# Softmax shares and a row of numbers as PSUM operands in a graph layer's edge loop

## The diff under test

The loads of the 15 words that hold the accumulators' numbers stand earlier, ahead of the cast of `srcx`. Each block of shares is multiplied once more, into the PSUM banks that held the softmax totals, and the items of the 79 groups take their shares from there; the nine repeated items still take them from `p_c` in SBUF. The row of numbers 0 to 127 is copied into PSUM behind the totals, and `places` in the loop reads it there; the two calls before the loop still read `iota_row`.

```diff
             link(v.tensor_copy(wword_i[:, :], wword[:, :]))
+            words = [v.value_load(wword_i[0:1, n:n + 1], min_val=0, max_val=1 << 24) for n in range(NWORD)]
             v.tensor_copy(srcx[:, 0:NM], ecol[:, 0, 0:NM])
...
-            def places(m):
+            def places(m, numbers=iota_row[:, :]):
 
                 c0, c1 = SB * m, min(SB * m + SB, NCX)
                 v.tensor_tensor(S[:, c0 % (2 * SB):c0 % (2 * SB) + c1 - c0, :],
-                                iota_row[:, :].unsqueeze(1).to_broadcast([P, c1 - c0, P]),
+                                numbers.unsqueeze(1).to_broadcast([P, c1 - c0, P]),
                                 dloc[:, c0:c1].unsqueeze(2).to_broadcast([P, c1 - c0, P]), ALU.is_equal)
...
-            totals = ps[:, 4:7, :].rearrange("p b n -> p (b n)")[:, 0:EB].rearrange("p (b c h) -> p c b h", b=CB, c=CC)
+            of_totals = ps[:, 4:7, :].rearrange("p b n -> p (b n)")
+            totals = of_totals[:, 0:EB].rearrange("p (b c h) -> p c b h", b=CB, c=CC)
+            iota_ps = of_totals[:, EB:EB + P]
+            v.tensor_copy(iota_ps, iota_row[:, :])
...
                 link(v.reciprocal(r, totals[:, c0:c1, :, :]))
+                v.tensor_tensor(totals[:, c0:c1, :, :], w, r, ALU.mult)
                 link(v.tensor_tensor(w, w, r, ALU.mult))
                 v.nop().then_inc(s("p_done"), 1)
 
             share(0)
-
-            words = [v.value_load(wword_i[0:1, n:n + 1], min_val=0, max_val=1 << 24) for n in range(NWORD)]
...
-                    places(i // 2)
+                    places(i // 2, iota_ps)
...
-                v.tensor_tensor(rows, rows, p_c[:, 2 * i:2 * i + 2, 0:HV].unsqueeze(3).to_broadcast([P, 2, HV, HD]), ALU.mult
+                if i < NG:
+                    c, b = 2 * i // CB, 2 * i % CB
+                    w = totals[:, c, b:b + 2, 0:HV]
+                else:
+                    w = p_c[:, 2 * i:2 * i + 2, 0:HV]
+                v.tensor_tensor(rows, rows, w.unsqueeze(3).to_broadcast([P, 2, HV, HD]), ALU.mult
                                 ).then_inc(s("dve_msg"), 1)
```

## What the kernel has to compute

```python
e = leaky_relu(e_src + e_dst, 0.2) * (1.0 + et_emb[edge_type]) * edge_weight[:, None]
e_max = zeros((n, h_)).at[dst].max(e)
e = exp(e - e_max[dst])
e_sum = zeros((n, h_)).at[dst].add(e)
alpha = e / (e_sum[dst] + 1e-10)
msg = h_src * alpha[:, :, None]                      # h_src = h[src], 8 heads of 64
out = zeros((n, h_, d_)).at[dst].add(msg).reshape(n, h_ * d_)
...
x = x + layernorm(out + x)                           # then the expert layer on layernorm(x)
```

## Where the time went without the edit

| | |
|---|---|
| median of 3 runs | 836.96 us (834.93 to 842.23) |
| profiled execution | 837.45 us, its span 835.6 us |
| busy over the span | TensorE 638.0 us, VectorE 497.8 us, GpSimd 307.3 us, ScalarE 233.2 us |
| the item multiplication on VectorE (`ring`, `nxb`, `xT`) | 37 of 1289 ns, 25 of 956 ns, 21 of 954 ns |
| the gathers on GpSimd (`ring`, `nxb`, `xT`) | 74 of 1211 ns, 50 of 1172 ns, 42 of 1135 ns |
| the addition to an accumulator on VectorE | 88 of 684 ns |

### Its profile

One profiled execution on the slowest core, in us unless ns is written; L12 is line 12 of the kernel. 1 busy time (PEld: TensorE's weight loads), 2 busy tenths in 40 slices (PEclk: granted clock), 3 DMA queues, 4 the chain that ended last, 5 costly groups with the idle time before them and its releaser, 6 DMA issues.

```text
span 835.6 us, 9476 instructions
## 1 busy us (share of the span) xinstructions
PE 638.0 (76%) x3122; PEld 301.1 (36%) x3122; DVE 497.8 (60%) x925; ACT 233.2 (28%) x555; POOL 307.3 (37%) x290
## 2 busy tenths in 40 slices
PE   2879997226999766676327999999999998898740
PEld 2646665122333222232117654433333332232210
DVE  1978888756999767766888674533333322232206
ACT  1354565024543333343236412110111111111100
POOL 1000001777888777777733002211222221212110
PEclk9989999557999999989755899999999999999975
DMA  8305653768588666786152003898999999999418
GB/s 242 98 8 158 172 169 99 180 173 257 166 288 306 181 184 184 220 302 182 55 226 89 38 1 133 333 347 322 404 409 407 413 413 413 413 407 383 145 55 315
DMA packets 69137, 194.02 MB, mean 232 GB/s; under 512 B 15495, under 2 KB 16625, under 8 KB 69090
## 3 DMA queue, kind: packets, MB, share of 16 engines
q1 hardware_dynamic: 37172, 99.80, 33.1%
q0 software_dynamic: 19440, 56.41, 22.0%
q10 hardware_dynamic: 12478, 37.23, 11.5%
HBM read 184.04 MB, written 16.58 MB: 240 GB/s over the span
## 4 chain that ended last, share of the span: by engine, by line
PE 40%; DMA 18%; POOL 18%; DVE 12%; issue 8%; ACT 2%; ACTq 2%; SPq 1%; POOLq 0%; DVEq 0%
PE ps L1023 11%; POOL ring L512 7%; POOL nxb L512 5%; PE ps L1036 5%; DMA arena<-in_L_ffn_W_dram 5%; PE ps L782 4%; POOL xT L512 4%; PE ps L918 3%; PE ps L1019 3%; PE ps L854 3%; DMA edge<-in_L_ffn_W_dram 3%; PE ps L873 2%; PE ps L963 2%; PE ps L957 2%; DMA arena<-edge_keys 2%
## 5 line engine op out<-in xcount | busy, mean ns | idle before, releaser
L512 POOL DMA_INDIRECT nxb<-h_rows,srcx x50 | 58.6, 1172 | 152.1 <-DMA h_rows<-ring 137.2
L1571 DVE TENSOR_TENSOR nxb<-ps,nxb 128x256 f32<-128x256 f32 (+1 forms) x33 | 14.0, 425 | 159.7 <-ACT nxb L738 98.7
L545 POOL DMA_INDIRECT y_rows<-nxb,slot_tab x32 | 33.4, 1043 | 201.7 <-ACT nxb L741 201.7
L512 POOL DMA_INDIRECT ring<-h_rows,srcx x74 | 89.6, 1211 | 22.6 <-issue 17.7
L918 PE MATMUL ps<-ring,edge 128*128 128x512 f32 x148 | 71.5, 619 | 29.3 <-DVE ring L1353 18.0
L1023 PE MATMUL ps<-arena,nxb 128*64 128x512 f32 x352 | 80.4, 598 | 0.0
L918 PE MATMUL ps<-nxb,edge 128*128 128x512 f32 x100 | 48.7, 623 | 25.3 <-ACT nxb L660 12.1
L782 PE MATMUL ps<-ident,nxb 128*128 128x128 f32 (+1 forms) x248 | 50.0, 320 | 23.1 <-ACT nxb L685 20.1
L782 PEld LDWEIGHTS ps<-ident,nxb 128*128 128x128 f32 (+1 forms) x248 | 38.7, 206 | 71.9 <-issue 66.4
L1036 PE MATMUL ps<-arena,nxb 128*64 128x512 f32 x260 | 63.9, 604 | 0.9 <-DVE nxb L1574 0.9
L1337 DVE TENSOR_TENSOR xn<-ps,xn 128x512 f32 x88 | 60.2, 684 | 5.4 <-PE ps L918 5.2
(11 more groups left out here) (288 smaller groups left out, 1094.0 us busy)
## 6 DMA issues: line engine op xcount, KB each, us to landing
arena<-in_L_ffn_W_dram SPq DMA_DIRECT2D x47, 1024.0 KB, 10.4
arena<-in_L_ffn_W_dram ACTq DMA_DIRECT2D x29, 1024.0 KB, 10.2
edge<-in_L_ffn_W_dram SPq DMA_DIRECT2D x20, 1024.0 KB, 9.9
arena<-edge_keys SPq DMA_DIRECT2D x22, 320.0 KB
ring<-y_rows SPq DMA_DIRECT2D x9, 512.0 KB, 5.9
ring<-edge_keys SPq DMA_DIRECT2D x10, 320.0 KB
h_rows<-ring SPq DMA_DIRECT2D x10, 256.0 KB, 2.4
nx_rows<-nxb SPq DMA_DIRECT2D x10, 256.0 KB, 2.0
```

The lines of the kernel that those rows point to most:

```text
L512: pool.indirect_dma_start(out=slot(k), out_offset=None, in_=h_d[:, :], in_offset=bass.IndirectOffsetOnAxis(ap=srcx[:, k:k + 1], axis=0)).t ...
L545: pool.indirect_dma_start(out=y_d[:, :], out_offset=bass.IndirectOffsetOnAxis(ap=at, axis=0), in_=yo[:, u, :], in_offset=None, bounds_chec ...
```

## Measured

The edit saved 2.6% of the run time.

The changed kernel takes 817.13 us (median of 10 runs, 812.08 to 821.29) where the kernel before takes 839.39 us in the runs beside it: ratio 0.9743, 95% interval 0.9709 to 0.9777. The profiled executions have spans of 810.3 and 835.6 us, a difference of 25.3 us.

What follows compares the result with a forecast made beforehand. The prediction took GpSimd's gathers to pace the loop; 25.6 us removed from them less 5.3 us for their later start gave 20.3 us gained. It forecast 817 us, range 807 to 829.

Steps and rivals of the forecast that it cites:

- The main cause: Loop over edge items, about 193 to 421 us: GpSimd sets the pace, issuing gathers with only 0.30 us between them.
- A multiplication whose operands are both in SBUF holds a gather up: Loop gathers: 1.33 us beside VectorE's multiplication from SBUF alone, 0.95 us beside an addition with one operand in PSUM.
- the way the prediction named to the other side: Loop: a PSUM operand as second source does not free GpSimd; late selection and extra multiplications leave about 843 us.
- What would remain: Loop gathers: 5 us of 30.6 us stay for nine items from SBUF and shares multiplied twice; 25.6 us removed.
- The stall at the end: End of the loop: stall stays, as GpSimd's own additions of 12.22 us still meet items with operands in SBUF.
- The register loads: Ahead of the selection: moved loads of about 9.4 us meet a 4.1 us wait, delaying the gathers' start by 5.3 us.
- The sum: Loop to the end of the kernel: 25.6 - 5.3 = 20.3 us gained, carried through because what follows waits for the loop.

## Review

### Why the prediction was right, and where its terms were off

**The main cause.** The gain comes from the operands in PSUM, because they free GpSimd, whose gathers set the pace of the loop. The 141 gathers from the 36th on took 207.8 us before and 178.6 us after. With the PSUM operands alone the kernel took 808.69 us (ratio to before 0.9631, 0.9584 to 0.9679); with the moved register loads alone it took 842.90 us (1.0021, 0.9983 to 1.0059).

**A multiplication whose operands are both in SBUF holds a gather up, one with an operand in PSUM does not.** The prediction read this from a gather of 1.33 us beside the one and a gather of 0.95 us beside an addition from PSUM. It held, also for an operand in PSUM as the second source, which was the way the prediction named to the other side (843 us). After the change a gather that began 0.11 us into a multiplication took 0.95 us. The whole loop bears it out: of the 141 gathers before, 68 began during a multiplication from SBUF and 66 of these took over 1.00 us; after the change 54 began during a multiplication with its shares in PSUM and none did. In all the profiles, every one of the 141 that took over 1.00 us began during a VectorE instruction with both operands in SBUF. With only the shares put back in SBUF the gathers took 199.3 us and the kernel 840.82 us. The Trainium skill states this in the page "SBUF — State Buffer", section "Who interferes with whom": a VectorE instruction with two SBUF inputs contends with a GpSimd instruction that reads SBUF, while one with at most one SBUF input, outside the two-port modes, does not. By that rule the gathers, which read their row numbers (`srcx`) from SBUF, keep their plain duration beside PSUM operands; the trace agrees, with 0.95 us against 1.33 to 1.62 us.

**What would remain.** The prediction left 5 us for the nine items still in SBUF and for the shares multiplied twice, so 25.6 us of 30.6 would go. This term was mis-sized: 178.6 us against the 177.2 us without any hold leaves 1.4 us, and 29.2 us went. In this profile only 4 of the 141 gathers took over 1.00 us. An instruction from SBUF cost the loop nothing unless a gather started during it.

**The stall at the end.** The prediction kept it, since the last items read SBUF while GpSimd adds `ln_beta` to ten tiles. One multiplication took 13.30 us before and takes 12.72 us after, beside GpSimd's 12.23 us of additions. Here the hold goes the other way: VectorE's instruction is the one that stands, until 0.82 us after the last of the ten. Which of the two began first made no difference: by the timelines the multiplication began 0.27 us ahead of the first addition before (400.64 and 400.91 us), and 0.33 us behind it after the change (375.21 and 374.88 us).

**The register loads.** The prediction said that they are most of the stand of 9.64 us before the first item, 9.4 us by its sum, that moved up they would meet a wait of 4.12 us and delay the gathers by 5.3 us, and that the earlier first item would bring little. The stand did move: 9.54 us ahead of the cast of `srcx`. The first item came 6.0 us earlier and that brought nothing, as the run with the loads alone shows. The delay of the first gather was 3.2 us in the profile of the changed kernel and 4.9 us in that of the loads alone, so 5.3 us is somewhat large for both; in the two profiles with one of the PSUM operands back in SBUF it was 4.2 and 5.4 us. In whole time it may be too small: the changed kernel's median is 8.4 us over that of the same kernel with the loads in their old place. The ratios of the two, 0.9743 and 0.9631, have intervals that do not overlap, so the move costs time here; its exact size stays open between the 3.5 us of the profiled spans and 8.4 us.

**The sum.** 25.6 - 5.3 = 20.3 us were forecast for the loop and the end. In the profiles 29.2 us came from the gathers and 3.2 us went to their later start, which makes 26.0 us at the end of the loop and 25.3 us over the span. The medians differ by 839.39 - 817.13 = 22.3 us, so the total came nearer than its terms. That is in part luck: the two terms missed by 3.6 and 2.1 us, both to the same side, which makes 5.7 us in the profiles, and the medians gained some 3 us less than the profiles for a reason that no term of the sum holds.

### What to carry to other kernels

When GpSimd's gathers pace a stage, look at the operands of what VectorE runs beside them: a loop instruction with two SBUF operands lengthened nearly every gather that started during it (66 of 68 for the multiplications before), and one operand in PSUM removed that at the same VectorE time (945 ns where it was about 955 ns). Read the duration of single gathers against the timeline of VectorE, not their mean. A serial cost such as a run of register loads belongs where the stage's pacing engine does not wait for it; here that was the old place, just ahead of the first item, because VectorE catches up there and the selection does not.

### What else the runs showed

**Only the start of a gather is exposed.** Gathers beginning during a multiplication from SBUF (0.96 us each) ended 0.82 us (before) and 0.83 us (shares in SBUF) after it, while one that had begun 0.32 us ahead of the multiplication took 0.95 us as usual. With the shares in SBUF 14 of the 141 gathers began 0.03 to 0.40 us ahead of such a multiplication, and none took over 0.96 us. Since a held gather ends 0.82 us after VectorE's instruction and a plain one takes 0.95 us, one that begins in the last 0.13 us of the instruction should lose nothing (an estimate from the two); before the change 15 gathers began in the last 0.07 us of a matrix, with the next multiplication not yet begun, and none of them took over 1.00 us. The cost therefore depends on how the two engines fall in step: the matrices, 42 of 0.68 us, cost 5.5 us when put back in SBUF alone, the 79 multiplications that the change had moved to PSUM 20.8 us.

**The granted clock of a fixed stretch reads lower with the register loads moved, mainly because the selection begins later.** TensorE waits for VectorE in the selection, and with the loads ahead of `srcx` it stood 8.73 us before its turn at 57.51 us. In the stretch from 60 to 70 us the granted clock (in the table by stretch the third number from the end, as a share of full speed) is 1.00 in the kernel with PSUM operands and the loads in their old place:

```profile
60.00:70.00 10.00, 10.00 (x149) 7.13 (x146) 8.49 (x14) 3.21 (x3) 0.00 (x0) 1.00 0.46 134
```

In the changed kernel the same row of the table has 0.82:

```profile
60.00:70.00 10.00, 9.36 (x125) 7.08 (x126) 9.12 (x30) 0.23 (x1) 0.00 (x0) 0.82 0.27 74
```

With the loads alone it was 0.67, with the row of numbers back in SBUF 0.72, with the shares back 0.70, and in the kernel before 0.94. But the stretch meets the selection at different points of its work. TensorE's first product of the selection begins at 55.09 us with the PSUM operands and the loads in their old place and at 56.32 us before, but at 60.51 to 61.35 us in the four profiles with the loads moved. Ten us counted from that product, with the PSUM operands and the loads in their old place, and then in the changed kernel:

```profile
55.09:65.09 10.00, 10.00 (x126) 7.63 (x127) 8.42 (x28) 2.37 (x3) 0.00 (x0) 0.78 0.22 73
```

```profile
60.64:70.64 10.00, 10.00 (x143) 7.69 (x143) 9.12 (x29) 0.87 (x2) 0.00 (x0) 0.85 0.27 74
```

Counted so, the kernel before has 0.76 and the other three with the loads moved 0.73 to 0.75. So all four began the selection later, but at the same point of the work the clock was not lower in all of them. It does go with the delay of the first gather: 3.2 us at 0.85, and 4.2 to 5.4 us at 0.73 to 0.75.
